# Two 128x512 subtractions of the ternary weights, moved from GpSimd to VectorE

**Profiler page.** The page is one execution under the profiler, slowest core; times in us unless marked ns, Lnnn a source line. Parts: engine busy times, 40 slices in busy tenths (PEclk is TensorE's granted clock), DMA queues, the critical chain, the costliest instruction groups (busy, mean ns, idle before and its releaser), DMA issues.

```text
span 86.2 us, 1979 instructions; the slowest of 8 cores (83.0 to 86.2 us)
## 1 busy us (share of the span) xinstructions
PE 73.5 (85%) x521; PEld 47.7 (55%) x521; DVE 58.6 (68%) x181; ACT 43.4 (50%) x96; POOL 31.1 (36%) x54
## 2 busy tenths in 40 slices
PE   2997489899987979999966599999999699696970
PEld 1335188577745736445522384543878387494860
DVE  3354689976638999978779417426745998986770
ACT  0601178973104988797785465694334345502510
POOL 5430699891000004999999000360000342000000
PEclk9999999999999999999999965999999999999999
DMA  0989959957992000000000000000000000001001
GB/s 3 167 261 282 320 172 242 259 139 145 289 257 65 0 0 0 11 0 0 0 0 0 0 8 0 4 0 0 0 8 0 0 0 0 4 4 61 8 0 61
DMA packets 5099, 5.96 MB, mean 69 GB/s; under 512 B 456, under 2 KB 4168, under 8 KB 5080
## 3 DMA queue, kind: packets, MB, share of 16 engines
q1 hardware_dynamic: 4800, 5.49, 24.2%
q10 hardware_dynamic: 288, 0.34, 1.8%
HBM read 3.99 MB, written 1.84 MB: 68 GB/s over the span
## 4 chain that ended last, share of the span: by engine, by line
PE 52%; DMA 13%; DVE 11%; issue 10%; SPq 7%; ACT 3%; POOL 1%; DVEq 1%; ACTq 0%; POOLq 0%
PE pv_bank L964 10%; PE score_bank L923 9%; DMA x_sb<-x 7%; PE max_bank L909 6%; DMA k_stack<-qk_parts 6%; SPq L348 4%; PE max_bank L826 3%; PE turn_max_bank L949 3%; PE max_bank L1080 2%; PE max_bank L1025 2%; PE max_bank L1009 1%; PE score_bank L1072 1%; PE score_bank L1080 1%; DVE k_masked L648 1%; PE max_bank L1010 1%
## 5 line engine op out<-in xcount | busy, mean ns | idle before, releaser
L686 DVE TENSOR_REDUCE neg_max<-max_bank 128x2 f32<-128x512 f32 x32 | 21.4, 689 | 5.6 <-PE max_bank L909 3.3
L569 ACT ACTIVATE probs<-score_bank 128x512 f32<-128x512 f32 x32 | 18.0, 597 | 7.1 <-PE score_bank L923 6.5
L923 PE MATMUL score_bank<-q_stack,k_stack 128*128 128x256 bf16 x64 | 13.9, 282 | 0.5 <-ACT fbv L542 0.5
L964 PE MATMUL pv_bank<-probs,v_hat 128*32 128x256 f32 x128 | 10.2, 397 | 0.4 <-ACT probs L569 0.4
L909 PE MATMUL max_bank<-k_stack,q_stack 128*128 128x256 bf16 x44 | 10.1, 275 | 0.4 <-DMA k_stack<-qk_parts 0.4
L908 PE MATMUL max_bank<-k_masked,q_direct 128*128 128x256 f32 x40 | 9.5, 384 | 0.4 <-DVE neg_max L686 0.4
L908 PEld LDWEIGHTS max_bank<-k_masked,q_direct 128*128 128x128 f32 x40 | 7.4, 190 | 1.8 <-issue 0.8
L923 PEld LDWEIGHTS score_bank<-q_stack,k_stack 128*128 128x128 bf16 x64 | 5.9, 101 | 3.1 <-issue 2.2
L972 PE MATMUL max_bank<-blank 128*128 128x512 bf16 x15 | 5.5, 537 | 2.2 <-DVE blank L608 1.6
L410 POOL TENSOR_TENSOR rstd_f<-var_eps_f,half_pow 128x2 f32<-128x2 f32 x2 | 1.4, 708 | 15.6 <-DVE var_eps_f L626 15.6
L909 PEld LDWEIGHTS max_bank<-k_stack,q_stack 128*128 128x128 bf16 x44 | 4.1, 97 | 4.7 <-issue 3.9
(11 more groups left out here) (228 smaller groups left out, 150.6 us busy)
## 6 DMA issues: line engine op xcount, KB each, us to landing
w_sb<-w SPq DMA_DIRECT2D x1, 904.0 KB, 9.0
qk_parts<-parts SPq DMA_DIRECT2D x4, 192.0 KB, 2.7
q_stack<-qk_parts SPq DMA_DIRECT2D x2, 384.0 KB
k_stack<-qk_parts SPq DMA_DIRECT2D x4, 192.0 KB
w_sb<-w SPq DMA_DIRECT2D x1, 512.0 KB, 6.8
qk_parts<-parts SPq DMA_DIRECT2D x4, 128.0 KB, 2.7
w_sb<-w ACTq DMA_DIRECT2D x1, 266.0 KB, 6.0
x_sb<-x SPq DMA_DIRECT2D x2, 128.0 KB, 4.3
```

What stands on the lines that cost most here:

```text
L569: nc.scalar.activation(probs[:, e % PROBS_RING, :], score_bank[e % RING][:, :], ACT.Exp, scale=SCALE).then_inc(exp_done, 1)
L686: nc.vector.tensor_reduce(neg_max[:, m // GROUP, :, m % GROUP], max_bank[m % RING][:, :].rearrange("p (t s) -> p t s", t=TT), AX.X, ALU.ma ...
L923: return nc.tensor.matmul(score_bank[e % RING][:, tile_of(t, S)], k_stack[n][:, half, j, tile_of(t)], q_stack[n][:, j, :], start=True, sto ...
L964: ins = nc.tensor.matmul(pv_bank[32 * c:32 * c + 32, b * S:(b + 1) * S], v_hat[n][:, t, a, 4 * b + c, :], probs[:, (g * GROUP + c) % PROBS ...
```

**Old kernel.**

| What | Value |
|---|---|
| time, median of three | 87.83 us |
| profiled execution: its time, the span of its slowest core (7) | 87.78 us, 86.2 us |
| spans of all cores | 83.0 to 86.2 us |
| busy, core 7: TensorE, VectorE, ScalarE, GpSimd | 73.5, 58.6, 43.4, 31.1 us |
| granted TensorE clock, 48 to 54 us: core 7, core 3 | 0.72, 1.00 |
| GpSimd's later work of the first tail, core 7: rstd_f at 53.81, rstd_a at 56.77, x_bc at 57.43 | 0.72, 0.69, 0.87 us |
| VectorE idle before kq at 58.81 (core 7) | 2.19 us |
| first matmul that reads tern (core 7) | 60.9 us |

**Reference program.**

```python
def _bitlinear(x, w_latent):
    scale = jnp.clip(jnp.mean(jnp.abs(w_latent), axis=1, keepdims=True), 1e-05, None)
    tern = jnp.clip(jnp.round(w_latent / scale), -1.0, 1.0)
    w = w_latent + (tern - w_latent)
    return x @ (w * scale).T
h = _bitlinear(x, w_fc) + gate * (x @ v.T @ fast_b.T @ u.T)
r = jnp.maximum(h, 0.0)
return _bitlinear(r * r, w_proj)
```

**Change tried.** GpSimd no longer runs the two subtractions at the end of `ternary`. VectorE runs them, as stages of the plan at steps 40 and 44, each behind its wait for the masks. In VectorE's order the first then stands between x1 and x2 of the first sequence's tail, the second between x2 and elu. The operation, the shapes and the semaphores are the same.

```diff
+TERN = [("ternary", 0), ("ternary", 1)]
+TERN_AT = (40, 44)
...
-    timed = [(BESIDE_AT, BESIDE), (PREP_AT, PREP), (TAIL0_AT, [(name, 0) for name in TAIL[1:]])]
+    timed = [(BESIDE_AT, BESIDE), (PREP_AT, PREP), (TERN_AT, TERN), (TAIL0_AT, [(name, 0) for name in TAIL[1:]])]
...
-                for m in range(2):
-                    pool.wait_ge(tern_signs, 2 * (HC + m))
-                    pool.tensor_tensor(tern[:, m, :], tern_pos[:, m, :], tern_neg[:, m, :], ALU.subtract).then_inc(tern_done, 1)
...
+            def ternary(m):
+
+                dve.wait_ge(tern_signs, 2 * (HC + m))
+                nc.vector.tensor_tensor(tern[:, m, :], tern_pos[:, m, :], tern_neg[:, m, :], ALU.subtract).then_inc(tern_done, 1)
```

More of the change, by code:

```diff
@@ L817, in _ @@
             run_plan(core=core,
-                     stages={"stats": stats_a0, "apply": apply, "direct": direct, "split": split, "v": v, "scales": scales,
+                     stages={"stats": stats_a0, "apply": apply, "direct": direct, "split": split, "v": v, "scales": scales, "ternary": ternary,
                              "round_max": round_max, "rest_max": rest_max, "yraw": yraw, "yscale": yscale,
```

**Effect.** Change in run time: -3.6%.

The kernel with the change takes 85.32 us (median of four runs, 84.44 to 86.22) against 87.75 us before (four runs, 87.56 to 88.08). The ratio is 0.964, 95% interval 0.9596 to 0.9684: about 3.2 us less. By the medians of all runs the ratio is 0.972, 2.4 us less. The run profiled is the one of 84.63 us, with a span of 83.0 us on core 0.

The account below looks back on a forecast made before the run. The prediction took VectorE's in-order queue, held up by GpSimd around 45 us, as the bound. It summed 87.8 - 1.7 - 1.4 = 84.7 us, 8 in 10 within 83.9 to 86.2; without the clock term about 86.1.

Parts of the forecast that it names:

- The term of the wait: Around 45 us, before TensorE turns y: its 1.66 us idle should go on every core, 1.7 us in the sum.
- The term of the clock: Right after TensorE's idle stretch: core 7's half-rate dip should go, up to 1.6 us of the slowest core, 1.4 summed.
- The terms that were to cost nothing: Two VectorE subtractions, 0.7 to 0.8 us each, fit idle 1.39 us before x2 and 2.19 us before kq, adding nothing.
- GpSimd's powers might shift by up to half a microsecond: GpSimd's powers beside the moved subtractions on VectorE might shift by half a microsecond.
- The feared late kq: Strongest way to no gain: second subtraction 0.9 us late before kq, TensorE idles, dip moves, adding 1.6 us: about 88.4 us.
- The step that went too far: Behind TensorE's idle stretch: with that stretch filled, the clock dip was expected to go, up to 1.6 us of the slowest core.

**Why the prediction was right.**

**The main cause.** A small subtraction on VectorE, 128x8 with both operands in SBUF (the on-chip memory), came due at the moment when GpSimd began its two 128x512 subtractions, also with both operands in SBUF, and waited until both were over: 2.60 us instead of 0.16, and 2.58 to 2.63 us on all eight cores. VectorE's later work stood behind it in order, and TensorE idled 1.66 us before it could transpose y, the scaled output of the attention. With the change in place and the same two subtractions run again on GpSimd into an unread tile, the 2.60 us and the 1.66 us came back and the kernel took 87.98 us, as before. With the subtractions left on GpSimd and begun only after the scaling of y, it took 84.73 us. What the change removes is the meeting; which engine subtracts made no difference in these runs.

**The rule that bears on it.** The Trainium skill, "SBUF — State Buffer", section "Who interferes with whom", says that a VectorE instruction with two SBUF inputs contends with a GpSimd instruction that reads SBUF, and that the order of issue decides which of the two blocks. The trace agrees for GpSimd's two-operand subtractions (2.60 us). Which of the two issued first it does not show: the row of the small subtraction starts at 44.94 us, that of GpSimd's subtractions at 45.02. The trace does not agree for GpSimd's one-operand masks, which read SBUF too. In the kernel after, an execution of the small subtraction that began 1.04 us into a mask of 2.08 us took 0.16 us. With a 2.44 us masking of 620 columns begun at the moment of the meeting, it took 0.17 us and the kernel 85.29 us. Here the measurement decides. The same section of the Trainium skill says that a VectorE instruction with at most one SBUF input, outside its two-port modes, stays free. In the run with the subtractions begun 0.18 us later on GpSimd, the scaling of y, one operand in PSUM, took its 0.48 us beside them, which agrees.

**The term of the wait, forecast at 1.7 us.** The prediction expected TensorE's idle before the transposition of y to go, and it went from 1.66 us to none. The worth of this alone can be read from cores whose mean clock stayed above 0.99. Their spans were 83.76 us on average in 13 runs of the kernel before (65 spans; 83.79 us in seven runs on a second chip) and 82.04 us in the four runs after the change (30 spans): 1.7 us.

**The term of the clock, forecast at 1.4 us.** The prediction expected the half-rate stretch behind the idle time to go with it. On core 7 of the kernel before, the wait ended at 48.25 us, and the granted clock was 1.00 up to 50 us and 0.50 to 0.52 from there to 53 us. With six useless products filling the wait, and the 2.64 us stall still there, the kernel took 86.39 us against 87.83 (ratio 0.9823, interval 0.9735 to 0.9910), about 1.5 us less, and every core stayed at a mean clock of 0.997 or more. So about half of the 3.2 us is time that TensorE lost after the wait, not in it. The size rested on one pair of cores, 86.2 and 84.6 us, and the sum took 1.4 of these 1.6 us without a reason. In the 13 runs of the kernel before, cores with a mean clock of 0.98 took 85.56 us on average, 1.8 us more than those at full clock.

**The terms that were to cost nothing.** Each 128x512 subtraction was estimated at 0.7 to 0.8 us on VectorE (doubling the 0.415 us of the half as wide product gives 0.83) and took 0.69. They were to fit into idle time, and did: VectorE's step kq, ahead of which the second one stands, still waited 1.28 us for TensorE. The forecast that GpSimd's powers might shift by up to half a microsecond held as well: the one beside the second subtraction (tile rstd_a) took 1.04 us, and 0.70 us where VectorE had no subtraction there. The feared late kq did not come. Its price of 88.4 us does not follow from the prediction's own terms: with the wait gone, the fall of the clock kept and 0.9 us lost ahead of kq, 87.8 - 1.7 + 0.9 gives 87.0 us.

**The step that went too far.** The prediction took the slowest core to be rid of the half-rate stretch once the idle stretch was filled. In the profiled run the stretch was gone from this place, but in two of four runs after the change one core still showed a mean clock of 0.98 and a span of 84.4 or 84.6 us. So the median of all four, 85.32 us, lies above the forecast 84.7. Where the clock fell in those two runs is not on record. In the two profiled executions with a one-operand masking in the subtractions' place it fell elsewhere: on one core to half rate from about 29 to 32 us, after TensorE had waited 2.88 us for the DMA into k_stack, on another from about 26 to 30 us, after such a wait of 1.53 us. That these waits bring the clock down is not shown, as a third core waited 1.81 us there and kept its clock.

**What the prediction did not see.** How narrow the meeting was. With the first subtraction merely waiting for the last mask, 0.18 us later and still on GpSimd, the small subtraction was through 0.1 us before GpSimd began, and the kernel took 85.04 us against 87.44 us.

**What to carry to other kernels.**

When one execution of a small instruction takes many times its median, look at which engine's instruction ends where it ends; here a 0.16 us operation ended with 2.50 us of two-operand GpSimd work. In this kernel such work did no harm where VectorE waited anyway or had its large operand in PSUM, and a later start did as much as another engine. And price an idle stretch of TensorE with the clock behind it: 1.66 us of waiting cost 1.7 us on cores whose clock held, and about 3.2 us on the slowest of eight.

**What the runs showed that was not expected.**

- The two GpSimd subtractions, 1.27 us each, run back to back, and VectorE was not let in between them: it waited for both.
- The contention also goes the other way. VectorE's 0.69 us subtraction stretched the 128x2 power that GpSimd began 0.2 us later from 0.70 to 1.04 us (1.03 to 1.04 on all eight cores).
- Two operands in SBUF on both sides do not always bring a stall. The first of the moved subtractions began 0.15 us into another 128x2 power of GpSimd (51.49 and 51.34 us), and both took their usual time, 0.69 and 0.72 us, on all eight cores.
